# A graph and expert network: mask operand in PSUM, 682 expert columns, edge ranks summed inside the gather loop

### Which function is being tuned?

```python
x = x + gnn0(layernorm(x))   # agg = segment_sum(x[src], dst); h = (1 + eps) x + agg; 4 matmuls, batch norm + elu between
x = x + moe(layernorm(x))    # 8 experts, top 2 of a softmax
x = x + gnn1(layernorm(x))   # attention sums over edges grouped by src
x = x + ffn1(layernorm(x))   # top 63 of each 128 nodes
# the experts, H = 682:
h1 = einsum('nc,ehc->neh', flat, w1); h3 = einsum('nc,ehc->neh', flat, w3)
h = silu(h1) * h3
y = einsum('neh,ech->nec', h, w2)
```

### What was edited?

- The masks compare with a copy of `iota` in PSUM (`iota_ps`) instead of the one in SBUF.
- The rank of an edge is no longer kept for each block: the scan goes to PSUM, its last column is kept (`held`), and scan times mark is added to one sum `rank_ps`. These steps stand between the loop's sums, after the second, fourth and sixth.
- The constants for the offsets (`later`, `ones`, `iotaT`) are made in the first block.
- The offsets are added to the positions one block at a time, five before each chunk of the first layer's statistics, and the positions become integers after the fifth chunk; the operations over all of `S` are gone.
- The experts work on 682 inner columns, 384 and 298, instead of 768. The host no longer pads w1 and w3.

```diff
+HR = 682
+HC = (HP // 2, HR - HP // 2)
+KP = [128] * (HM - 1) + [HR - (HM - 1) * 128]
...
+            iota_ps = psT[0][1][:, 0:WIN]
+            rank_ps, scan_ps = psT[0][0][:, 0:T1], psT[1][0][:, 0:T1]
...
+                ch.step(nc.vector.tensor_copy(iota_ps, iota[:, :]))
...
                     nc.vector.tensor_tensor(
                         oh[:, h * HT:(h + 1) * HT, :],
-                        iota[:, :].unsqueeze(1).to_broadcast([128, HT, WIN]),
+                        iota_ps.unsqueeze(1).to_broadcast([128, HT, WIN]),
...
                     one_hots(0, 0)
+                    nc.vector.memset(rank_ps, 0.0).then_inc(s_rank0, 1)
...
                                                     psA[i // 2][:, i % 2, :, :], ALU.add).then_inc(s_banks, 1)
-                        if rank:
-                            dve.wait_ge(s_rank, w * NB + g + 1)
-                            flat = same[:, bass.ds(g, 1), :].rearrange("p a t -> p (a t)")
-                            nc.vector.tensor_tensor_scan(S[:, bass.ds(g, 1), :].rearrange("p a t -> p (a t)"),
-                                                         flat, flat, 0.0, ALU.add, ALU.max)
+                            if rank and i in (1, 3, 5):
+                                r = (w * NB + g) * 4
+                                flat = same[:, bass.ds(g, 1), :].rearrange("p a t -> p (a t)")
+                                dve.wait_ge(s_rank, r + i // 2 + 1)
+                                if i == 1:
+                                    nc.vector.tensor_tensor_scan(scan_ps, flat, flat, 0.0, ALU.add, ALU.max).then_inc(s_rank, 1)
+                                elif i == 3:
+                                    nc.vector.tensor_copy(held[:, bass.ds(g, 1)], scan_ps[:, T1 - 1:T1])
+                                    nc.vector.tensor_tensor(before_[:, :], flat, scan_ps, ALU.mult).then_inc(s_rank, 1)
+                                else:
+                                    dve.wait_ge(s_rank0, w + 1)
+                                    nc.vector.tensor_tensor(rank_ps, before_[:, :], rank_ps, ALU.add).then_inc(s_rank, 1)
...
+                dve.wait_ge(s_rank0, 1)
+                nc.vector.tensor_copy(pos[:, :], rank_ps).then_inc(s_ranked, 1)
...
                 nc.gpsimd.memset(zero[:, :], 0.0).then_inc(s_zero, 1)
-                nc.gpsimd.memset(ones[:, :], 1.0)
-                ch.step(nc.gpsimd.memset(later[:, :], 1.0))
-                ch.step(nc.gpsimd.affine_select(out=later[:, :], in_=later[:, :], compare_op=ALU.is_gt, fill=0.0,
-                                                base=0, pattern=[[1, 128]], channel_multiplier=-1))
-                ch.step(nc.gpsimd.iota(iotaT[:, :], pattern=[[1, HT]], base=0, channel_multiplier=HT,
-                                       allow_small_or_imprecise_dtypes=True))
-                pool.sem_inc(s_k2, 1)
...
-                ch.step(nc.vector.tensor_tensor(S[:, :, :], S[:, :, :],
-                                                gr[:, 2, :].unsqueeze(2).to_broadcast([128, NB, T1]), ALU.add))
-                ch.step(nc.vector.tensor_tensor(S[:, :, :], S[:, :, :], same[:, :, :], ALU.mult))
-                ch.step(nc.vector.tensor_reduce(pos[:, :], S[:, :, :].rearrange("p k t -> p t k"), AX_X, ALU.add))
...
+                def offsets(k):
+                    dve.wait_ge(s_off, k + 1)
+                    nc.vector.scalar_tensor_tensor(
+                        pos[:, :], same[:, bass.ds(k, 1), :].rearrange("p a t -> p (a t)"), gr[:, 2, bass.ds(k, 1)],
+                        pos[:, :], ALU.mult, ALU.add).then_inc(s_off, 1)
+
+                def places():
+                    dve.wait_ge(s_off, NB + 1)
+                    ch.step(nc.vector.tensor_copy(pos_i[:, :], pos[:, :]))
+                    nc.vector.tensor_scalar(row_i[:, :], pos_i[:, :], ET - 1, None, ALU.bitwise_and)
+                    ch.step(nc.vector.tensor_scalar(pos_i[:, :], pos_i[:, :], 7, None, ALU.arith_shift_right))
+                    nc.vector.scalar_tensor_tensor(posd[:, :], row_i[:, :], float(T3), pos_i[:, :], ALU.mult, ALU.add).then_inc(s_pos, 1)
...
                     with loop(nc, dve, 0, CN - 1) as c:
+                        if l == 0:
+                            for j in range(NB // (CN - 1)):
+                                offsets(c * (NB // (CN - 1)) + j)
                         chunk(c, CW, CW)
+                    if l == 0:
+                        places()
...
-                    nc.scalar.activation(dst_half(n, 0), raw[:, n, :], ACT.Copy, scale=WS).then_inc(s_ehi, 1)
+                    nc.scalar.activation(dst_half(n, 0), raw[:, n, 0:cols(n)], ACT.Copy, scale=WS).then_inc(s_ehi, 1)
...
-                            last = nc.tensor.matmul(psH[2 * w3 + q][:, :], xh[:, i, sx, 128 * k:128 * (k + 1)],
-                                                    weights(e, 2 * w3 + k, sw, q * HQ, HQ),
+                            last = nc.tensor.matmul(psH[2 * w3 + q][:, 0:HC[q]], xh[:, i, sx, 128 * k:128 * (k + 1)],
+                                                    weights(e, 2 * w3 + k, sw, q * HQ, HC[q]),
...
-                                last = nc.tensor.matmul(psY[:, :], hh[:, i, sh, 128 * m:128 * (m + 1)],
-                                                        weights(e, 4 + n, sw, (m - 3 * n) * D, D),
+                                last = nc.tensor.matmul(psY[:, :], hh[0:KP[m], i, sh, 128 * m:128 * (m + 1)],
+                                                        weights(e, 4 + n, sw, (m - 3 * n) * D, D)[0:KP[m], :],
```

More of the change, by code:

```diff
@@ L172, in program @@
         s_rank = sem("s_rank")
+        s_k2 = sem("s_k2")
+        s_rank0 = sem("s_rank0")
+        s_ranked = sem("s_ranked")
         o = 104 * KB
-        S = at("S", 33 * KB, [128, NB, T1])
+        before_ = at("before_", 35 * KB, [128, T1])
+        later = at("later", 70 * KB, [128, 128])
+        ones = at("ones", 70 * KB + 512, [128, 128])
+        iotaT = at("iotaT", 71 * KB, [T3 // HT, HT])
+        held = at("held", 71 * KB + 128, [128, NB])
+        pos = at("pos", 94 * KB, [128, T1])
         same = at("same", 72 * KB, [128, NB, T1], F16)
@@ L277, in _ @@
                 nc.gpsimd.memset(accT[:, :, N:NACC], 0.0).then_inc(s_pad, 1)
+                nc.gpsimd.memset(ones[:, :], 1.0)
+                ch.step(nc.gpsimd.memset(later[:, :], 1.0))
+                ch.step(nc.gpsimd.affine_select(out=later[:, :], in_=later[:, :], compare_op=ALU.is_gt, fill=0.0,
+                                                base=0, pattern=[[1, 128]], channel_multiplier=-1))
+                ch.step(nc.gpsimd.iota(iotaT[:, :], pattern=[[1, HT]], base=0, channel_multiplier=HT,
+                                       allow_small_or_imprecise_dtypes=True))
+                pool.sem_inc(s_k2, 1)
                 nc.gpsimd.memset(rec0[:, :], PB).then_inc(s_rec0, 1)
@@ L480, in program @@
         ones16 = at("ones16", 1 * KB + 4800, [128, 128], F16)
-        later = at("later", 92 * KB, [128, 128])
-        ones = at("ones", 92 * KB + 512, [128, 128])
-        pos = at("pos", 94 * KB, [128, T1])
         pos_i = at("pos_i", 96 * KB, [128, T1], I32)
         row_i = at("row_i", 98 * KB, [128, T1], I32)
-        iotaT = at("iotaT", 100 * KB, [T3 // HT, HT])
         gr = at("gr", 102 * KB, [128, 4, NB])
@@ L499, in program @@
         s_c2 = [sem(f"s_c2{i}") for i in range(4)]
-        s_k2 = sem("s_k2")
+        s_off = sem("s_off")
         s_zero = sem("s_zero")
@@ L537, in load_expert @@
             for j, name in enumerate(("w1", "w3")):
-                sp.dma_start(raw[:, e * PIECES + 2 * j:e * PIECES + 2 * j + 2, :],
+                sp.dma_start(raw[:, e * PIECES + 2 * j:e * PIECES + 2 * j + 2, 0:HR],
                              a["L0_ffn_" + name][e].rearrange("(k p) h -> p k h", p=128)).then_inc(s_raw[e], 16)
@@ L688, in _ @@
                 nc.vector.tensor_scalar(blk_i[:, :], iotaT[:, :], NB - 1.0, None, ALU.min).then_inc(s_blk, 1)
+                dve.wait_ge(s_ranked, 1)
+                dve.sem_inc(s_off, 1)
+                def offsets(k):
[9 more added lines that the diff above has]
+                    nc.vector.scalar_tensor_tensor(posd[:, :], row_i[:, :], float(T3), pos_i[:, :], ALU.mult, ALU.add).then_inc(s_pos, 1)
                 def stats(l, m, c, ci, w):
@@ L768, in _ @@
                 pe.wait_ge(s_k2, 1)
-                nc.tensor.matmul(psR[:, 0:NB], later[:, :], S[:, :, T1 - 1], start=True, stop=True)
-                nc.tensor.matmul(psR[:, 32:32 + NB], ones[:, :], S[:, :, T1 - 1], start=True, stop=True).then_inc(s_cnt, 1)
+                pe.wait_ge(s_ranked, 1)
+                nc.tensor.matmul(psR[:, 0:NB], later[:, :], held[:, :], start=True, stop=True)
+                nc.tensor.matmul(psR[:, 32:32 + NB], ones[:, :], held[:, :], start=True, stop=True).then_inc(s_cnt, 1)
                 pe.wait_ge(s_w1, 16)
@@ L865, in program @@
         s_ehi = sem("s_ehi")
+        s_clear = sem("s_clear")
         s_elo = sem("s_elo")
```

(23 more changed lines are left out.)

### What did one profiled run look like?

One profiled execution on the slowest core, in us unless ns is written; L12 is line 12 of the kernel. 1 busy time (PEld: TensorE's weight loads), 2 busy tenths in 40 slices (PEclk: granted clock), 3 DMA queues, 4 the chain that ended last, 5 costly groups with the idle time before them and its releaser, 6 DMA issues. The chain is left out here.

```text
span 2644.9 us, 37718 instructions
## 1 busy us (share of the span) xinstructions
PE 1871.8 (71%) x9564; PEld 1346.7 (51%) x9565; DVE 1496.6 (57%) x3113; ACT 636.0 (24%) x1252; POOL 1493.3 (56%) x1583
## 2 busy tenths in 40 slices
PE   3888888876979851403999998267877777741597
PEld 2667666643434441402666665156665556530366
DVE  6555544457657561391333332547666666668698
ACT  4000000014556540161333332121111111111343
POOL 3777777725777777265663000757777777751000
PEclk8665655568989966556999999568788888865699
DMA  7333333340000050322111110331111111130100
GB/s 219 104 102 105 101 99 101 99 147 1 1 1 1 15 180 1 138 55 63 36 37 39 36 36 26 91 73 25 25 26 26 25 25 26 25 14 0 24 24 26
DMA packets 112944, 145.41 MB, mean 55 GB/s; under 512 B 46660, under 2 KB 82372, under 8 KB 112764
## 3 DMA queue, kind: packets, MB, share of 16 engines
q0 software_dynamic: 60160, 86.81, 14.0%
q1 hardware_dynamic: 52729, 57.99, 7.1%
HBM read 115.41 MB, written 29.18 MB: 55 GB/s over the span
## 5 line engine op out<-in xcount | busy, mean ns | idle before, releaser
L1445 POOL DMA_INDIRECT g<-tab_d,recs x416 | 456.3, 1097 | 149.1 <-issue 126.5
L466 PE MATMUL psA<-oh,G 128*128 128x128 f32 x1568 | 435.4, 438 | 83.7 <-DMA G<-xn_d,gat_i 34.5
L570 POOL DMA_INDIRECT rec_d<-str__1696,stp x392 | 392.8, 1002 | 174.0 <-issue 96.4
L292 POOL DMA_INDIRECT G<-xn_d,gat_i x392 | 391.9, 1000 | 144.4 <-issue 130.4
L466 PEld LDWEIGHTS psA<-oh,G 128*128 128x128 f32 x1568 | 340.8, 304 | 178.3 <-issue 83.5
L1586 PE MATMUL psS<-vv,oh 128*125 128x260 f32 x832 | 304.6, 518 | 127.9 <-DVE acc L1521 127.9
L793 PE MATMUL psZ<-z,W 128*128 (+1 forms) x1344 | 264.1, 359 | 38.9 <-DVE z L713 38.9
L1586 PEld LDWEIGHTS psS<-vv,oh 128*125 128x125 f32 x832 | 177.2, 242 | 222.2 <-DVE acc L1521 184.4
L425 DVE TENSOR_TENSOR accT<-accT,psA 128x256 f32 x392 | 165.1, 421 | 220.5 <-PE psA L466 194.5
L1197 PE MATMUL psH<-we,xh 128*128 x1344 | 238.2, 327 | 0.4 <-issue 0.3
L623 ACT ACTIVATE z<-psZ,vec 128x500 f32 (+2 forms) x112 | 70.8, 634 | 660.6 <-PE psZ L786 550.8
(11 more groups left out here) (248 smaller groups left out, 2743.2 us busy)
## 6 DMA issues: line engine op xcount, KB each, us to landing
raw<-in_L_ffn_w SPq DMA_DIRECT2D x16, 768.0 KB, 10.2
xs_d<-zero SPq DMA_DIRECT2D x1, 7168.0 KB
xs<-xs_d SPq DMA_DIRECT2D x56, 128.0 KB, 2.0
y_d<-yv POOLq DMA_DIRECT2D x56, 128.0 KB, 2.0
g<-tab_d,recs POOLq DMA_INDIRECT x416, 2.5
G<-xn_d,gat_i POOLq DMA_INDIRECT x392, 2.8
rec_d<-str__1696,stp POOLq DMA_INDIRECT x392
raw<-in_L_ffn_w SPq DMA_DIRECT2D x16, 384.0 KB, 10.6
```

What stands on the lines that cost most here:

```text
L292: pool.indirect_dma_start(out=G[:, i, :], out_offset=None, in_=xn_d, in_offset=bass.IndirectOffsetOnAxis(ap=gat_i[:, t:t + 1], axis=0)).th ...
L466: last = nc.tensor.matmul(psA[i // 2][:, i % 2, h, :], G[:, i, 128 * h:128 * (h + 1)], oh[:, i, :], start=True, stop=True)
L570: pool.indirect_dma_start(out=rec_d.rearrange("p (t r) -> (p t) r", r=2), out_offset=bass.IndirectOffsetOnAxis(ap=stp[:, h, j:j + 1], axis=0),
L1445: pool.indirect_dma_start(out=g3[:, n % BODY, j, :], out_offset=None, in_=tab_d, in_offset=bass.IndirectOffsetOnAxis(ap=recs[:, t, 1:2], a ...
```

### How fast was the old version?

| | before |
|---|---|
| median of 3 runs | 2651.6 us |
| the profiled execution's own time | 2646.54 us |
| its span in the profile | 2644.9 us |
| busy: PE, DVE, POOL, ACT | 71%, 57%, 56%, 24% |
| granted TensorE clock, mean | 0.763 |
| 392 gathers (L292), GpSimd busy | 391.9 us, mean 1000 ns |
| gathers in 180 to 230 us, in 430 to 480 us | 40, 38 |
| 392 scatters of records (L570), GpSimd busy | 392.8 us, mean 1002 ns |

### What did the forecast say?

GpSimd was taken to pace the gathers and end the second block with scatters, TensorE to pace the experts. Savings 10 + 10 + 23 + 1 = 44 us gave 2608 us, range 2592 to 2626 us.

### What happened to the run time?

Faster: a run takes 1.2% less time than it did.

| | before | after |
|---|---|---|
| median | 2650.76 us (4 runs) | 2620.88 us (4 runs, 2618.86 to 2622.28) |
| ratio to before, 95% interval | | 0.988 (0.9864 to 0.9897) |
| span of the profiled execution | 2644.9 us | 2620.7 us |
| first gather starts at | 37.7 us | 36.4 us |
| first to last gather of the first block | 512.6 us | 502.0 us |

The lower rows are start times of single instructions in the two traces and their differences; they add up to the spans. The program is 29.9 us shorter by the medians, 24.2 us by the two profiled spans. The gathers gave 10.6 us, the positions 10.2 us, the experts 4.9 us. The attention stage, whose code is the same, is 3.8 us longer. Over the fourteen kernels of this study it took 575.7 to 589.0 us from its first to its last gather; the last part of the account of the prediction says what differs there.

The account below looks back on a forecast made before the run.

Parts of the forecast that it names:

- the three large terms: Gather loop, positions and expert loop: forecast savings of 10, 10 and 23 us.
- The gathers: First block's gather loop, GpSimd-paced: one mask operand in PSUM returns about half of 20 us excess, -10 us.
- The ranks inside the loop: Gather loop: a copy and two 392-wide operations, about 1.3 us of VectorE a round, should cost nothing.
- The way to slower: Rank operations delay masks and sums about 2 us in 25 ranked rounds, +50 us, 2669 us; slower 0.03.
- The positions: Second block: ends with GpSimd's scatters, which may start at about 600 instead of 609.8 us, -10 us.
- The experts: Expert loop, TensorE-paced: second half at 298 columns saves 0.43 us a tile, 24 us over 56, taken as 23.
- The rest: Converting fewer weight columns, hidden behind the scatter of tokens: 1 us at most.

### Why was the prediction right, and where its sum was not?

The forecast was 2608 us against 2651.6 us; the chip took 2620.88 us, a ratio of 0.988 (0.9864 to 0.9897). The direction and two of the three large terms held; the third, the experts, gave a fifth of what was forecast. The time still fell inside 2592 to 2626 us because that range was wide enough to hold the loss of most of one term, not because the step behind that term was right.

**The gathers: forecast 10 us, measured 10.6 us between the first and the last gather.** The claim was that GpSimd's gathers pace the loop at 1.25 us each, that a gather is held up when it starts while a mask with both operands in SBUF runs (1.45 instead of 0.95 us), and that an operand in PSUM ends that. The change shortened the mean gather from 1000 to 966 ns, 13.3 us over 392 gathers, of the 20 us by which they had exceeded 0.95 us; the forecast took half. In the trace of before, a gather that begins more than 0.04 us into a mask is longer by what is left of the mask less 0.13 us. With only the mask operand moved into PSUM it was 962 ns and the loop 502.1 us; with all of the change but the masks back in SBUF 1015 ns and 521.0 us. So the operand alone carries this term. The Trainium skill, in SBUF — State Buffer, section SBUF: two separate sides, says that VectorE and GpSimd share a pair of SBUF ports as a lock, which a VectorE operation with two SBUF inputs takes against a GpSimd operation that reads SBUF, and that whichever starts first holds it while the other fully blocks. The trace agrees: up to 0.52 us longer beside a mask with two SBUF inputs, and 0.95 us, not longer, beside a mask with one.

**The ranks inside the loop: forecast free, measured free.** With the steps added to the loop the gathers took 502.0 us, in the kernel before with only the masks changed 502.1 us. The way to slower, that they hold up masks and sums by 2 us a round, did not come: VectorE had the time.

**The positions: forecast 10 us, measured 10.2 us.** The second block ends with GpSimd's scatters, not with the dense layers: in the kernel after the layers end at 974 us and the last scatter starts at 1058 us. So only the start of the scatters counts. TensorE's wait for constants fell from 11.45 to 3.11 us, and the positions came 48.7 instead of 58.9 us after the last gather. Two runs confirm what bounds the block: with the offsets before the statistics instead of between them the positions came 20.5 us earlier and the last scatter 18.9 us earlier, with no delay of the layers; and with 40 scatters moved out of the block the program was another 59.5 us shorter.

**The experts: forecast 23 us, measured 4.9 us. This is the term that failed.** Its step was: twelve products fall by 0.43 us, TensorE paces every tile, so 56 tiles give 24 us. The products did fall by 0.43 us (1.95 to 1.52 us). Two things took it back.

First, half of the tiles are not paced by their products. The loop's body holds two tiles, and the one with the loop's return took 7.60 us before and 7.66 us after. What paces it is TensorE's sequencer, which issues the products, branches and loads the expert numbers into registers. At the start of the down product it waits for the first half of the hidden rows (activations that VectorE makes), and from there to the first product after the return it takes 3.57 us before, 3.58 us after and 3.58 us with the down product over 128 rows: 2.05 us for issuing, 0.49 us for the branch, 0.77 us for the register load, 0.25 us to the product. Shorter products in front of the return only lengthen TensorE's idle time there, from 0.69 to 1.02 us. Moving the cut showed it: with the loop returning after the transposes, where products are queued to cover the return, the same work fell from 389.7 to 364.8 us. The 0.69 us of idle time stands in the trace of before; the prediction did not ask what it is counted from.

Second, the last block of the down product was cut from 128 to 42 rows, which the prediction did not price. Its weights are loaded after an idle 0.21 us, and the next load of 128 rows after another 0.21 us; the same work over 128 rows, with zeros in 86 of them, takes 0.20 us less a tile (6.49 against 6.68 us), and the expert loop 389.7 instead of 396.6 us. In the Trainium skill, TensorEngine Tiling (Array Packing), section Key Properties, a change of the array's tiling mode drains TensorE. The idle times agree with that, if 42 rows are run in another mode than 128; no row here names the mode.

The sum closes: 27 tiles in the middle of a turn gained 0.23 us each, 6.1 us, 26 at the return lost 0.06 us each, 1.6 us, and the loop's two ends gained 0.4 us: 4.9 us, as measured. Put the other way, the 42 rows took 7.0 us, and without them the columns gave 11.9 us, half of the forecast 23, because only half of the tiles are paced by products. Where the return is mostly hidden and 128 rows are kept, the columns were worth 16.9 us (381.7 to 364.8 us); in the tiles without a return of a loop of six tiles about 0.4 us each, against the forecast 0.43 us.

**The rest: forecast 1 us, measured 1.6 us between the first scatter of tokens and the first expert product.** In the four kernels with 768 columns this stretch took 94.6 to 94.7 us, in the ten with 682 columns 92.8 to 93.3 us, so the columns did it; that it is the shorter conversion of the weights is not shown.

**What stays open:** the attention stage, whose code nobody changed, took 575.7 to 589.0 us between its first and last gather in the profiles of this study, so sums of terms agree with the medians only to some 5 us. The idle time between its first and last gather was 125.5 to 125.6 us in every profile (the rows below add the wait before the first); what differs is the gathers' own duration. The first row is of the kernel after, the second of the same with the offsets before the layers (count, busy us, mean ns, idle before):

```profile
L1484 POOL DMA_INDIRECT g<-tab_d,recs x416 | 460.0, 1106 | 148.8 <-issue 126.5
```

```profile
L1482 POOL DMA_INDIRECT g<-tab_d,recs x416 | 450.2, 1082 | 149.5 <-issue 126.5
```

In both, all gathers above 1.0 us (116 and 111) begin beside a VectorE operation with two SBUF inputs, as in the first block; the mask there still reads `iota` in SBUF. With the offsets first this stage was shorter in all four kernels (575.7 to 579.1 us) than in any of the ten others (580.7 to 589.0 us). Why the operations fall differently was not tested.

With the offsets and positions before the layers, the down product over 128 rows, the expert loop cut after the transposes and 40 scatters moved from the second block to the expert tiles, the kernel took 2502.67 us, a ratio of 0.9432 (0.9414 to 0.945) to the kernel before.

### What carries over to other kernels?

A saving per tile times the number of tiles needs the period of each kind of tile first: list the starts of one instruction over the loop, and where periods alternate, find what the long one is counted from, by the distance that stays the same between two versions. Then check it against the sequencer's own instructions, because two events that lie a fixed time apart give the same constancy. Cut a loop where products are still queued, so that the registers are loaded behind them. Where a block ends on one engine's long list of transfers, start that list as early as the data allow, before work that has slack.

### What did the runs show of the hardware?

- After three of four long returns TensorE's clock fell for one tile. In the loop of six tiles with 682 columns, the trace of TensorE shows 2.07 us idle, and then the twelve products that elsewhere take 2.12 us take 3.62 us:

```profile
1495.71 2.13 PE L1255 MATMUL psY<-we,hh 128*128 x18
1499.91 0.43 PE L1223 MATMUL psTx<-ident,xs 128*128 128x128 f32 x2 [2.07 <-issue]
1500.36 3.62 PE L1234 MATMUL psH<-we,xh 128*128 x12
```

The busy times by stretch of the same kernel (length; PE, PEld, DVE, ACT, POOL busy; granted clock, DMA share, GB/s) give the granted clock before and after:

```profile
1492.00:1498.00 6.00, 5.84 (x47) 4.21 (x45) 2.38 (x5) 2.10 (x7) 0.54 (x1) 1.00 0.15 44
...
1500.00:1503.00 3.00, 2.98 (x12) 1.51 (x13) 0.42 (x1) 0.38 (x1) 0.00 (x0) 0.64 0.28 87
```

It fell from 1.00, the level of 2.4 GHz, to a mean of 0.64 over 3 us, part of which must be at 1.2 GHz, and the tile took 8.23 instead of 6.56 us. In the kernel with 768 columns the returns of 8.55 us left 1.65 us idle, and the twelve products behind them took 2.12 us. Shorter products thus made a later stretch slower. The idle time alone does not decide it: after the first long return, with 2.11 us idle, the clock stayed at 1.00 and the twelve products took 2.12 us.
- A mask with two SBUF inputs lengthened a gather that began while it ran by what was left of the mask less 0.13 us, 0.52 us at most in the trace of before. Gathers that began up to 0.035 us after the mask were not lengthened (0.95 us). How often that happens depends on where the gathers fall: the same masks gave a mean gather of 1000 ns in one order of VectorE's work and 1015 ns in another.
- Loading registers from SBUF on TensorE took 0.32, 0.55 and 0.77 us for 1, 2 and 3 registers. Four registers took 0.33 to 0.35 us where the index of the first was a multiple of four and 1.0 to 1.3 us where it was two more than that, in turns; seven took 1.05 to 1.10 and 1.71 to 1.73 us in the same way. A loop whose loads all start at a multiple of four was not run.
- Twelve products of 298 columns keep the pace of their columns, 0.127 us each (1.52 / 12), with weight loads of 98 ns beside them.
